# Attention value products: bursts of four steps from six probability buffers

## The edit

Value products are issued for four steps at once in every fourth step, where they were issued for two steps in every second; the probabilities have six buffers, where they had four. At the end of a pass the last four steps' products follow, where it was the last two.

```diff
-NPROB = 4
+NPROB = 6
+BURST = 4
...
                     for f, st in enumerate(plan):
                         scores(f + 1, j)
                         maximum_chunk(f, 0)
-                        if f and f % 2 == 0:
-                            value_products(f - 2)
-                            value_products(f - 1)
+                        if f and f % BURST == 0:
+                            for before in range(f - BURST, f):
+                                value_products(before)
                         maximum_chunk(f, 1)
                         if st[3]:
                             item_products(f)
-                    value_products(NS - 2)
-                    value_products(NS - 1)
+                    for before in range(NS - BURST, NS):
+                        value_products(before)
```

## The computation

```python
attn1 = jnp.einsum('bhqd,bhkd->bhqk', q, k)
attn2 = jnp.einsum('bhqd,qkd->bhqk', q, rk2)     # rk2 = rel_k[clip(kpos - qpos, -20, 20) + 20]
attn = jax.nn.softmax((attn1 + attn2) / scale, axis=-1)
w1 = jnp.einsum('bhqk,bhkd->bhqd', attn, v)
w2 = jnp.einsum('bhqk,qkd->bhqd', attn, rv2)
x = (w1 + w2).transpose(0, 2, 1, 3).reshape(B, S, E)
out = x @ Wo.T + bo
```

## Where the time went without the edit

| what | value |
|---|---|
| median of the runs | 4319.97 us |
| the profiled execution's own time, its span | 4309.1 us, 4307.0 us |
| granted TensorE clock, mean | 0.914 |
| TensorE busy, of 30396 matmuls | 3640.3 us (85%) |
| VectorE, ScalarE, GpSimd busy | 2757.9, 2069.7, 826.1 us |
| value products, L602, 8704 instructions | 558.0 us busy |
| maxima on VectorE, L842, 1980 instructions | 1300.3 us, mean 682 ns |
| band additions, L824 and L870, 726 and 577 | mean 285 and 310 ns |
| exponentials, L714, 1024 instructions | 1037.4 us, mean 1023 ns |

### Its profile

One profiled execution on the slowest core, in us unless ns is written; L12 is line 12 of the kernel. 1 busy time (PEld: TensorE's weight loads), 2 busy tenths in 40 slices (PEclk: granted clock), 3 DMA queues, 4 the chain that ended last, 5 costly groups with the idle time before them and its releaser, 6 DMA issues. The chain is left out here.

```text
span 4307.0 us, 90998 instructions
## 1 busy us (share of the span) xinstructions
PE 3640.3 (85%) x30396; PEld 2257.3 (52%) x30396; DVE 2757.9 (64%) x5240; ACT 2069.7 (48%) x3009; POOL 826.1 (19%) x497
## 2 busy tenths in 40 slices
PE   7699999999999999999936599869789984699990
PEld 4244444444444444444413488557644443599990
DVE  6578787888878787888826444532255555457773
ACT  6266666666666666666602222222233232346661
POOL 0522222222222222222200000000000000423335
PEclk9599999999999999999967699989889995899995
DMA  6411111111111111111151111000000001336654
GB/s 220 125 45 39 35 29 39 32 39 33 33 39 38 31 32 36 36 40 27 38 145 35 56 29 29 0 20 0 22 0 0 0 0 48 134 106 229 232 201 122
DMA packets 188626, 257.86 MB, mean 60 GB/s; under 512 B 72169, under 2 KB 147785, under 8 KB 182409
## 3 DMA queue, kind: packets, MB, share of 16 engines
q1 hardware_dynamic: 170781, 173.84, 13.8%
q0 software_dynamic: 17376, 78.13, 5.2%
HBM read 196.40 MB, written 68.29 MB: 61 GB/s over the span
## 5 line engine op out<-in xcount | busy, mean ns | idle before, releaser
L842 DVE TENSOR_TENSOR att_kmax<-att_kmax,ring 128x512 f32<-128x512 f32 x1980 | 1300.3, 682 | 192.8 <-PE ring L504 180.0
L714 ACT ACTIVATE att_prob<-score 128x1024 f32<-128x1024 f32 x1024 | 1037.4, 1023 | 578.5 <-DVE score L870 358.4
L504 PE MATMUL ring<-att_q,att_k 96*128 96x512 bf16 (+3 forms) x2508 | 773.0, 359 | 45.7 <-DVE att_kmax L842 26.3
L504 PE MATMUL score<-att_q,att_k 128*128 128x512 bf16 (+3 forms) x2434 | 628.4, 353 | 45.4 <-issue 29.1
L602 PE MATMUL oacc<-att_prob,att_v 128*32 128x256 f32 (+1 forms) x8704 | 558.0, 376 | 0.0
L504 PEld LDWEIGHTS ring<-att_q,att_k 96*128 96x128 bf16 x2508 | 234.4, 98 | 468.5 <-DVE att_kmax L842 236.8
L602 PEld LDWEIGHTS oacc<-att_prob,att_v 128*32 128x32 f32 x8704 | 266.6, 109 | 272.7 <-issue 171.7
L767 POOL PARTITION_ALL_REDUCE att_allmax<-att_kmax x66 | 214.2, 3245 | 986.9 <-DVE att_kmax L842 981.1
L1921 POOL DMA_INDIRECT slots<-moe_xtok,places x64 | 64.2, 1003 | 1564.0 <-ACT moe_xtok L2108 1544.8
L504 PEld LDWEIGHTS score<-att_q,att_k 128*128 128x128 bf16 x2434 | 218.0, 101 | 211.8 <-ACT att_prob L714 47.7
L824 DVE TENSOR_TENSOR ring<-ring,att_band 128x147 f32<-128x147 f32 (+2 forms) x726 | 206.7, 285 | 148.4 <-PE ring L504 118.3
(11 more groups left out here) (265 smaller groups left out, 6486.8 us busy)
## 6 DMA issues: line engine op xcount, KB each, us to landing
att_qband<-q_parts SPq DMA_DIRECT2D x216, 64.0 KB, 2.2
att_q<-q_parts SPq DMA_DIRECT2D x216, 64.0 KB, 2.2
att_k<-k_late SPq DMA_DIRECT2D x216, 64.0 KB, 2.2
att_k<-k_early SPq DMA_DIRECT2D x216, 64.0 KB, 2.2
slots<-in_blank SPq DMA_DIRECT2D x1, 9984.0 KB, 33.4
moe_xg<-slots SPq DMA_DIRECT2D x39, 256.0 KB, 2.9
results<-moe_y SPq DMA_DIRECT2D x39, 256.0 KB, 2.2
ffn_wb<-router_rows SPq DMA_DIRECT2D x64, 128.0 KB, 3.3
```

The source lines that it names most:

```text
L504: mm = nc.tensor.matmul(out[:, c - a:d - a], k[early][u][0:rows, kt * P:(kt + 1) * P], q[u][0:rows, c:d], start=True, stop=True)
L714: nc.scalar.activation(prob[f % NPROB][:], score[f % 2][:], ACT.Exp, scale=0.25).then_inc(exp_done, 1)
L842: nc.vector.tensor_tensor(here, here, acc[:], ALU.max).then_inc(again_read, 1)
```

## Expected

Attention was taken as limited by TensorE and VectorE together, coupled by three ring buffers. Plain steps +9, band steps +18, band steps with band items +7, item steps -21 us sum to +13 us: 4333 us, range 4300 to 4358 us.

## Timing with the edit

New time over old: 1.0137, so slower.

The changed kernel takes 4381.16 us (median of 4 runs, 4374.4 to 4384.11) beside 4320.83 us of the kernel before: 60 us more, a ratio of 1.0137 with a 95% interval of 1.0121 to 1.0153. It is 1.4% slower, clear of the noise; the forecast was slower too, but 4333 us with a range that ended at 4358 us.

A forecast was written before the change was run, and what follows sets the result against it.

The forecast's parts named there:

- merging two bursts saves TensorE about 0.22 us in four steps: TensorE in attention: merging two bursts saves about 0.22 us in four steps, 256 times; 56 us if all counted.
- The two parts that the prediction named: TensorE around a burst: about 0.09 us of switching before it and about 0.1 us after its own work.
- the two more buffers open no wait: Probability buffers in attention: none becomes a new wait, as before each burst a free one is left, as now.
- Plain steps: Attention without items or bands: VectorE starves, four steps need about 5.8 us; +0.15 us in 60 groups, +9 us.
- Steps with an item: TensorE's steps with idle VectorE: saving holds, about 0.25 us each in 52 band-item and 32 value-item groups, -21 us.
- Steps with bands: Band additions, no VectorE idle: backlog just misses covering the burst, some 0.25 us more in 72 groups, +18 us.
- The groups that make band items as well as add bands: Attention groups with both band additions and band items: 0.2 us more in 36 groups, +7 us.

## Review

### Why the prediction was wrong

The change issues the value products of four steps in one stretch of TensorE, where two stretches of two steps had it, and gives probabilities six buffers for four. The kernel went from 4320.83 to 4381.16 us, 60 us slower; 4333 us was forecast. In each step TensorE also makes two chunks of 512 columns for VectorE, which takes their maximum; the chunks go through three ring buffers. In band steps VectorE adds bands to scores and chunks as well, in item steps TensorE makes one more piece of work, and plain steps have neither.

The main cause: value products are the work with which TensorE fills its waits for VectorE, and bunching them starves VectorE first and TensorE afterwards. The burst of four keeps new chunks away for about 1.9 us; the three ring buffers run dry, and VectorE idles 0.93 to 1.17 us after a burst in plain steps (0.31 us after each short one before) and 0.43 us in steps 24 to 27 of a head, which are band steps and in which it had not idled at all. Then the chunks of four steps come with no product between them, faster than VectorE reads (0.62 us a chunk, 4.33 us for seven), and TensorE is held for buffers: its idle time ahead of chunks rose from 45.7 to 108.1 us. For the steps with no or few bands (12 to 23 of each head) the switch of limits is shown by taking half of the maxima's columns away from both versions: then the long burst gains 0.15 to 0.34 us in four steps there, where with whole maxima it had gained 0.15 us in one place and lost 0.13 to 0.81 us in the others. For the band steps the same pair of runs does not show it, as they then lost 1.06 us in four for 0.58. There the trace of the change itself does: VectorE was busy for all of the 6.64 us of steps 24 to 27 before, and for 6.79 of 7.22 us after, the rest being its wait for the chunk behind the burst.

Point by point:

- That merging two bursts saves TensorE about 0.22 us in four steps, by one pair of switches between the two kinds of matmuls, was right. With maxima and exponentials both halved, four plain steps fell to 5.44 us from 5.68, 0.24 us less. (The two parts that the prediction named, 0.09 and 0.1 us, add up to 0.19; the second measures 0.14.)
- That the two more buffers open no wait was right: alone they gave 4323.44 us beside 4320.96.
- Plain steps were forecast at about 5.8 us for four, +9 us in all. Steps 12 to 15 took 5.53 us and steps 16 to 19 took 5.86 us, on average as before (5.68). VectorE did starve, but the sum is close to zero.
- Steps with an item were taken as TensorE's alone, so that the saving of 0.25 us would hold, -21 us. This step failed. Four steps with band items went from 7.70 to 7.84 us, and the groups with most of the items (steps 8 to 19 of the even heads, 0 to 7 of the odd) came to about +5 us together. The idle time of VectorE in the kernel before was read as room, as 0.64 us in a period of two steps; it waited so twice in a period, 1.23 us of 3.85 us. But it is room only while a burst lies between the chunks. In the changed kernel VectorE idled 0.59 us during an item, then four chunks came in a row, so that TensorE was held for a ring buffer (0.50 us ahead of the item's weights, 0.21 us of it seen on the matmul), and after the next burst VectorE idled 1.50 us. The kernel before:

```profile
1092.63 0.69 DVE L842 TENSOR_TENSOR att_kmax<-att_kmax,ring 128x512 f32<-128x512 f32 x1 [0.59 <-PE ring L504]
1093.95 1.94 DVE L842 TENSOR_TENSOR att_kmax<-att_kmax,ring 128x512 f32<-128x512 f32 x3 [0.63 <-PE ring L504]
```

The changed kernel:

```profile
1007.91 2.48 DVE L843 TENSOR_TENSOR att_kmax<-att_kmax,ring 128x512 f32<-128x512 f32 x4 [0.59 <-PE ring L505]
...
1009.25 0.91 PEld L511 LDWEIGHTS ring<-att_qband,ktab 96*128 96x128 bf16 x16 [0.50 <-DVE att_kmax L843]
1009.26 1.09 PE L511 MATMUL ring<-att_qband,ktab 96*128 96x32 bf16 x16 [0.21 <-DVE att_kmax L843]
...
1010.92 1.93 PE L603 MATMUL oacc<-att_prob,att_v 128*32 128x256 f32 x32
...
1013.22 1.94 DVE L843 TENSOR_TENSOR att_kmax<-att_kmax,ring 128x512 f32<-128x512 f32 x3 [1.50 <-PE ring L505]
```

- Steps with bands were forecast to lose 0.25 us in four, +18 us. The mechanism was right, VectorE's backlog does not cover the burst, but this is the second step that failed, a term that was mis-sized: steps 24 to 27 lost 0.58 us, 28 to 31 lost 0.33 to 0.47 us, and the mixed steps 20 to 23 lost 0.53 us (even heads) and 0.81 us (odd heads). All of steps 20 to 31 hold about 52 of the 56 us that the attention grew by. The 0.81 us was VectorE's alone: halving the exponentials left these steps at 7.16 us, and with halved maxima the long burst gained there (6.05 us against 6.35). The groups that make band items as well as add bands were forecast at +7 us; steps 0 to 7 of the even heads, where these lie, came to about -4 us, a figure that the loop's turn blurs by several us.
- A second effect in the band steps was left out of the sum. The burst also delays the next scores; ScalarE idled 1.01 us after one burst, where it had idled 0.43 us. Halving the exponentials brought the loss from 60 us down to 48 us (4370.96 against 4323.11 us), so about 12 us hang on their length. VectorE's wait after the burst shrank with it, from 0.43 to 0.18 us in steps 24 to 27, so that there the length of the exponentials costs by way of the starvation and not beside it.

The order of TensorE's stream is what makes a burst a wait for others. The Trainium skill states in "PSUM — Partial Sum Buffer", section "Engine vs sequencer instructions", that matmuls start and complete in program order; the traces agree, every chunk after a burst starts when the burst has ended, 1.86 us after its start. In "Perfetto Trace Analysis", section "Optimization Strategy", the Trainium skill says that the same gap repeating on the engine that should be saturated can mean too few buffers in SBUF or PSUM. The trace fits that: the gaps of VectorE repeat once in each burst, and they are there with six probability buffers, since the buffers that ran dry were the three of the ring. That a fourth ring buffer would close them was not run.

What is not settled: with both maxima and exponentials halved, band steps with the long burst still took 6.21 us, against 5.86 us for halved maxima and short bursts. Its timeline shows TensorE waiting for maxima and for an exponential in a step without products. What causes this loss with both halved stays open; that such a round trip has a share in the 60 us of the whole change is argued from that timeline, not measured. With whole maxima and whole exponentials VectorE's own time accounts for the loss of steps 24 to 31 (6.79 busy of 7.22 us for 6.64 of 6.64, and 7.05 of 7.42 us for 6.96 of 7.10).

### What to carry to other kernels

Before merging bursts of independent work on one engine, work out for how long the other engines then get nothing, and compare it with what their buffers hold; the buffers that count are those of the stream that pauses, not those of the work that is bunched. Independent work on an in-order engine is the filler for its waits: look at what the stretch between two bursts looks like without it, and not only at the burst. Idle time of a neighbour in the profile before is no reserve when it comes from the very spacing that the change removes. This is drawn from one kernel.

### What the runs showed of the hardware

A burst of 16 float32 products took 1.00 us from its start to the next bf16 matmul and one of 32 took 1.86 us, so that 0.14 us of each burst does not grow with its length, and another 0.09 us lies ahead of it (0.31 us from the start of the last chunk to the burst, where two bf16 matmuls follow each other in 0.22 us). The maximum over 256 columns took 0.42 us and over 512 columns 0.68 us on average; the exponential over 512 columns 0.60 us and over 1024 columns 1.02 us. The granted TensorE clock hardly moved with the spacing of the products: 0.98 from 1000 to 1300 us of the span before, 0.99 after, both near the upper of its two levels, 2.4 GHz. The Trainium skill advises in "Perfetto Trace Analysis", section "Matmul Optimizations", to execute matmuls back to back in batches because of the engine's power scaling; here that gained nothing: the longer batches came with 0.99 for 0.98 and a kernel 60 us slower.
